# Two layer norms from one set of statistics, and fewer filler products, ahead of the first attention

**Profiler page.** The page is one execution under the profiler, slowest core; times in us unless marked ns, Lnnn a source line. Parts: engine busy times, 40 slices in busy tenths (PEclk is TensorE's granted clock), DMA queues, the critical chain, the costliest instruction groups (busy, mean ns, idle before and its releaser), DMA issues.

```text
span 1439.0 us, 24211 instructions
## 1 busy us (share of the span) xinstructions
PE 1347.7 (94%) x10108; PEld 1157.6 (80%) x10108; DVE 971.6 (68%) x1708; ACT 774.6 (54%) x1260; POOL 207.2 (14%) x103
## 2 busy tenths in 40 slices
PE   9999999999999799888799999789999999998898
PEld 8999533799633588687688999769899999987786
DVE  8745777745777767566677767776677767768454
ACT  3445888545788545454545554634445544436344
POOL 0110776100677200002001000001000000000100
PEclk9999999999999999999899999899999999999899
DMA  9456364135464213035233453064355555232200
GB/s 355 111 201 189 100 181 121 67 132 170 128 197 121 76 68 121 1 139 202 99 136 142 171 180 132 23 242 132 134 187 176 169 194 192 73 152 102 77 1 23
DMA packets 30836, 194.82 MB, mean 135 GB/s; under 512 B 4212, under 2 KB 4340, under 8 KB 14727
## 3 DMA queue, kind: packets, MB, share of 16 engines
q1 hardware_dynamic: 30726, 193.27, 39.6%
HBM read 183.03 MB, written 3.93 MB: 130 GB/s over the span
## 4 chain that ended last, share of the span: by engine, by line
PE 73%; DVE 15%; ACT 7%; POOL 3%; issue 2%; DMA 0%; DVEq 0%; SPq 0%; ACTq 0%
PE PS L358 56%; PE PS L978 6%; PE PS L987 5%; DVE WL L301 3%; PE PS L363 3%; POOL WK L1173 2%; PE PS L619 1%; PE PS L460 1%; POOL WL L308 1%; DVE WK L1790 1%; ACT WK L1765 1%; ACT WH L294 1%; DVE WK L1795 1%; ACT WK L1336 1%; DVE SM L535 1%
## 5 line engine op out<-in xcount | busy, mean ns | idle before, releaser
L301 DVE TENSOR_TENSOR WL<-w,WH 128x768 fp32r<-128x768 f32 x373 | 355.6, 965 | 205.9 <-ACT WH L294 203.2
L294 ACT ACTIVATE WH<-w 128x768 fp32r<-128x768 f32 x381 | 315.4, 840 | 256.5 <-PE PS L358 243.0
L358 PE MATMUL PS<-XS,WH 128*128 128x256 f32 x2292 | 422.3, 287 | 14.2 <-DVE XS L485 7.1
L358 PEld LDWEIGHTS PS<-XS,WH 128*128 128x128 f32 x2292 | 359.5, 192 | 18.5 <-issue 11.1
L358 PE MATMUL PS<-XS,WL 128*128 128x256 f32 x1146 | 326.2, 285 | 0.0
L358 PEld LDWEIGHTS PS<-XS,WL 128*128 128x128 f32 x1146 | 220.1, 192 | 0.0
L1111 DVE TENSOR_TENSOR WK<-PS,WK 128x1024 f32<-128x1024 f32 x128 | 156.6, 1223 | 55.5 <-ACT PS L1055 54.5
L1173 POOL TENSOR_TENSOR WK<-WK 128x1024 f32<-128x1024 f32 x64 | 152.6, 2387 | 207.8 <-ACT WK L1052 207.8
L358 PE MATMUL PS<-WH,GS 128*128 128x256 f32 x864 | 159.6, 283 | 4.6 <-issue 1.4
L1055 ACT ACTIVATE PS<-PS 128x1024 f32<-128x1024 f32 x128 | 129.4, 1011 | 34.3 <-PE PS L978 34.2
L358 PEld LDWEIGHTS PS<-WH,GS 128*128 128x128 f32 x864 | 134.6, 188 | 7.7 <-issue 4.5
(11 more groups left out here) (265 smaller groups left out, 2013.0 us busy)
## 6 DMA issues: line engine op xcount, KB each, us to landing
w<-f2W_in SPq DMA_DIRECT2D x40, 1152.0 KB, 5.4
w<-Wrel_in SPq DMA_DIRECT2D x12, 1152.0 KB, 7.5
WK<-qrep_in SPq DMA_DIRECT2D x16, 768.0 KB, 5.6
w<-f1Wi_in SPq DMA_DIRECT2D x8, 1152.0 KB, 5.3
w<-f1Wo_in SPq DMA_DIRECT2D x8, 1152.0 KB, 5.4
w<-f3Wqkv_in SPq DMA_DIRECT2D x6, 1152.0 KB, 15.1
RT<-qg_rows SPq DMA_DIRECT2D x16, 384.0 KB, 6.4
RT<-AS SPq DMA_DIRECT2D x32, 192.0 KB, 6.7
```

The costliest lines, as they stand in the source:

```text
L294: A.e.activation(w_hi(i), w_raw(i), ACT.Copy).then_inc(*hi("w", i))
L301: V.e.tensor_tensor(w_lo(i), w_raw(i), w_hi(i), ALU.subtract).then_inc(*lo("w", i))
L358: ins = T.e.matmul(o, l, r, start=i == 0 and first, stop=i == n - 1 and last, skip_group_check=lint)
```

**Starting point.**

| what | value |
|---|---|
| time, median of 3 runs | 1440.65 us (1436.98 to 1444.83) |
| the profiled execution's own time | 1440.82 us |
| its span | 1439.0 us |
| TensorE busy (PE) | 1347.7 us, 94% |
| VectorE busy (DVE) | 971.6 us, 68% |
| ScalarE busy (ACT) | 774.6 us, 54% |
| TensorE's share of the chain that ended last | 73% |
| filler records (L460), whole kernel | 156 |
| filler records between 505.2 and 515.6 us | 44 |

**Reference program.**

```python
def _layernorm(x, axis=-1, eps=1e-05):
    m = jnp.mean(x, axis=axis, keepdims=True)
    v = jnp.var(x, axis=axis, keepdims=True)
    return (x - m) / jnp.sqrt(v + eps)
...
        def _ln(x, g, b):
            m = jnp.mean(x, axis=-1, keepdims=True)
            v = jnp.mean((x - m) ** 2, axis=-1, keepdims=True)
            return (x - m) * jax.lax.rsqrt(v + LN_EPS) * g + b
        normed = _ln(hidden_states, g1, b1)
        scores = jax.nn.sigmoid(jnp.einsum('bld,d->bl', normed, Wr) + br)
...
        h = hidden_states + merged
...
    x = x + _L0_ffn_ref(_layernorm(x, axis=-1)[None], ...)[0]
```

**Modification.** The statistics of `x3` now serve both norms. With the variance v of a row and e = 1e-5, the once normed row has the variance v/(v+e), so the twice normed row is (x - m) / sqrt(v(1+e) + e*e). ScalarE makes this root first (scale 1.00001, bias 1e-10), then the root for the once normed rows. VectorE writes `HN` straight from `x3`, and writes the once normed rows `xn3` only behind its part of the copies out of the transposes. The second set of filler products is gone, and the first has 7 in place of 14.

```diff
-WARM = (14, 8, 8, 8, 8)
+WARM = (7, 8, 8, 8, 8)
...
         def adj_vec():
             V.e.memset(AhTt[:, 0:128], 0.0).then_inc(*vec("zero"))
+            V.e.memset(sm("eps2", 1), 1e-10).then_inc(*vec())
...
         def l0ffn_pe():
             warm("f0a", WARM[0])
-            warm("f0b", WARM[1])
...
         def l0ffn_act():
             A.wait_ge(vec, "xadd", 2)
             feed_act(fq + NPAIR - 1)
-            act_sqrt("f0a")
-            act_sqrt("f0b", ACT.Sigmoid)
+            fetch("f0a", ACT.Sqrt)
+            A.wait_ge(vec, "f0a", "moments", 1)
+            A.wait_ge(vec, "tiny")
+            A.e.activation(sm(("f0b", "rs"), 2), sm2(("f0a", "ag"), 2)[:, :, 1], ACT.Sqrt,
+                           bias=sm("eps2", 1), scale=1.00001).then_inc(*act("f0b", "sqrt"))
+            A.e.activation(sm(("f0a", "rs"), 2), sm2(("f0a", "ag"), 2)[:, :, 1], ACT.Sqrt,
+                           bias=col("eps")).then_inc(*act("f0a", "sqrt"))
+            fetch("f0bthen", ACT.Sigmoid)
...
         def l0ffn_vec():
             feed_vec(fq + NPAIR - 1)
-            vec_ln("f0a", x3, xn3, D)
-            vec_ln("f0b", xn3, HN, D, lambda m: V.wait_ge(vec, "f0a", m))
+            ag, once, twice = sm2(("f0a", "ag"), 2), sm(("f0a", "rs"), 2), sm(("f0b", "rs"), 2)
+            V.wait_ge(vec)
+            for m in range(2):
+                V.e.bn_aggr(ag[:, m, :], sm(("f0a", "st", m), 18)).then_inc(*vec("f0a", "moments", m))
+            V.wait_ge(act, "f0b", "sqrt")
+            V.e.reciprocal(twice, twice).then_inc(*vec())
+            V.wait_ge(vec)
+            for m in range(2):
+                V.e.tensor_scalar(HN[:, m, :], x3[:, m, :], ag[:, m, 0:1], twice[:, m:m + 1],
+                                  ALU.subtract, ALU.mult).then_inc(*vec("f0b", m))
+            V.wait_ge(act, "f0a", "sqrt")
+            V.e.reciprocal(once, once).then_inc(*vec())
+            V.wait_ge(vec)
             affine_vec("nT0", "f0g1", "f0b1")
+            for m in range(2):
+                V.e.tensor_scalar(xn3[:, m, :], x3[:, m, :], ag[:, m, 0:1], once[:, m:m + 1],
+                                  ALU.subtract, ALU.mult).then_inc(*vec("f0a", m))
```

**Predicted.** The prediction took TensorE's filler products to set the time where the change acts. Removing 15 products (30 records, 0.218 us each) saves 6.5 us: 1440.65 - 6.5 = 1434.2 us, range 1430.0 to 1438.8 us eight times in ten.

**Outcome.** Run time stayed within half a per cent, down by 0.4%.

The kernel takes 1432.8 us (median of 20 executions, 1427.08 to 1437.54) against 1438.37 us before (20 executions, 1433.58 to 1444.83). The ratio is 0.996 with a 95% interval of 0.9949 to 0.9972: faster by 5.6 us, or by 4.0 to 7.3 us with the interval. A single execution strays by more than the gain; the profiled one of after took 1437.31 us (span 1435.4 us), at the slow end of its kernel, so its span is only 3.6 us shorter than that of before.

What follows compares the result with a forecast made beforehand.

Steps and rivals of the forecast that it cites:

- the two must go together: Ahead of the transposes: with fillers cut but no new norm, the second normalisation would hold the transposes until 513.4 us.
- The fillers, not the norms, set the time: Ahead of the transposes: 44 filler records took 10.35 us, with normed rows ready over 2 us before the transposes could begin.
- The price of the removed products: TensorE's fillers: 0.218 us of full clock per record, so removing 15 products (30 records) saves 6.5 us.
- Rows from the place of the first norm: VectorE makes the twice normed rows from 508.18 us, ready at 508.8 and 509.45 us, about when the fillers end.
- ScalarE's load of the sigmoid's table: Follows the second root near 508.2 us, ends with its dummy call near 509.7, ahead of copies due near 510.4.
- The fillers end near 509.4 us: Ahead of the transposes: the remaining fillers end near 509.4 us, with the clock full from about 507.1 us.
- The once normed rows, made later, hide: Writing them later costs VectorE 1.27 us where it idled 1.66 us ahead of the next weight rest.
- The way to a slower kernel: After the transposes, the grant may fall to 0.50; 16 us at half speed costs 8 us, ending at 1442.

**Why the prediction was right, and where a step was off.**

**The main cause.** The change is 5.6 us faster (ratio 0.996, 0.9949 to 0.9972) because 15 filler products, TensorE work whose results nobody reads, left the path that TensorE alone had set. With the new norms and all 22 products kept, the kernel took 1440.0 us, a ratio of 1.0013 (0.9993 to 1.0032) to the kernel before: no gain. With 7 products and the old norms it was 3.0 us faster (ratio 0.9979, 0.9962 to 0.9996), and its chain of waits then ran through the second norm instead. The rest of the gain needed both: the fillers cut, and the rows ready early enough to use the room. The prediction had said that the two must go together. At equal mean granted clock (a straight line through the 103 executions of all six kernels, an estimate) the gains are 6.9 us for the change, 3.3 us for the cut fillers with the old norms, and 0.1 us for the new norms with all fillers.

**The fillers, not the norms, set the time.** The prediction read this from a chain that ran through 44 filler records, with the normed rows ready over 2 us before the transposes. This was right, and the kernel with the norms alone shows it: its rows were complete at 508.1 us and its transposes began at 514.95 us.

**The price of the removed products.** The prediction took 0.218 us of full clock a record, 6.5 us for 30 records. The traces give the same price in the changed kernel (3.06 us for 14 records) and with 14 products (6.08 us for 28), and the stretch is 6.5 us shorter once the moment of the clock's rise is put on equal footing. As a forecast of the whole kernel, 6.5 us was 0.9 us more than the median measured, within the interval of 4.0 to 7.3 us. The forecast time itself, 1434.2 us, stood on a median before of 1440.65 us from 3 executions, where 20 give 1438.37 us. So the start was 2.3 us too high and the gain 0.9 us too large, and the two errors partly cancel: the forecast lies 1.4 us above the measured 1432.8 us. Part of that nearness is luck. The 0.9 us goes with the clock: the 20 executions of the change had a mean grant of 0.9708, 35 of the kernel before had 0.9722, and at equal clock the gain is 6.9 us (6.1 to 7.7). Whether the change itself lowers the clock a little stays open: the 56 executions with the new norms average 0.9711 and the 47 with the old ones 0.9721, a difference of 0.0011 (0.0001 to 0.0021).

**Rows from the place of the first norm.** The prediction had the twice normed rows ready at 509.45 us; they were ready at 509.57 us. ScalarE's load of the sigmoid's table, with the small call behind it, was foreseen to end near 509.7 us and ended at 509.76 us. Both right, and both ahead of the copies.

**The fillers end near 509.4 us.** This step was off. They ended near 511.2 us. The prediction carried the clock's rise at 507.1 us over from the trace before, as if it belonged to the kernel. The work ahead does not fix it: in five executions with at least 7 products at this place, TensorE spent 1.6, 2.1, 2.6, 4.9 and 4.9 us of its fillers at 1.2 GHz ahead of the rise, and in each the same work had gone before. They are five kernels with one profile each, and no two profiles of the same kernel were compared; but the 20 executions of the changed kernel alone have mean grants from 0.967 to 0.977, the three slowest at 0.967 and the three fastest at 0.974 to 0.977. In the profiled execution of the change the low stretch was 3.3 us longer than in that of before and cost 1.7 us, so that this pair shows 4.8 us locally and not 6.5. The Trainium skill, "TensorE: Matmul & The Clock Gate", "What's actually happening", says that the activity monitor runs free of the kernel, so the number of slow products differs from run to run. These traces agree that it differs. The same section of the Trainium skill puts the variation of the moment at 500 ns either way; from the first transpose to the rise these five traces took 2.7, 3.2, 3.7, 6.0 and 6.0 us, a far wider spread, and the measurement decides.

**The once normed rows, made later, hide.** Right, nearly to the full: they took VectorE 1.26 us and made ScalarE wait 0.32 us for a bias behind them, while the chain stayed on TensorE.

**The way to a slower kernel.** The prediction feared that the clock would fall after the transposes, with less work ahead of the pause. It didn't in the profiled execution: in the changed kernel the grant is 1.00 from 511 us on, through the pause behind the transposes. The clock's risk lay in how late it rises, and 50 us further on, where it had fallen during an idle time of 2.43 us and made two groups of products 1.06 us longer than in the trace before. With one product in place of 7 it stayed at 0.50 until 516.7 us, and the 48 records behind the copies took 9.81 us in place of 7.12 us. Even so that kernel was 5.0 us faster than before (2.4 to 7.5), and the executions here can't tell it from the change.

**What to carry to other kernels.**

Filler products in program order are work like any other: as soon as they outlast the wait that they bridge, they are the critical path, and a chain of waits that passes through them says so. Count them against the moment when their successor's input is ready. Shortening the chain beside them brings nothing until they are cut, and cutting them brings only as much as that chain allows (3.0 us here, against 5.6 us for both).

Don't carry the moment of a clock change from one trace to a forecast as a fixed time. Price work at full clock, and put beside it half of what the low stretches of several traces differ by (here up to 3.3 us, so 1.7 us).

**What the runs showed of the hardware.**

TensorE's clock was granted at 0.50 (1.2 GHz) for 1.6 to 4.9 us of unbroken filler work, with the same four transposes and the same pause of 5.3 us ahead of it. Behind another idle time of 2.43 us, in code that no edit touched, two groups of products took 1.12 and 2.01 us in the trace of the change, where the grant had fallen during the pause, and 0.66 and 1.41 us in the trace before, where it fell later.

An idle time of 3.19 us on TensorE, behind 7 filler products, left the grant at 1.00, so the length of an idle time alone does not say whether the clock falls. After a single product and 2.47 us of idle time the grant, already at 0.50, stayed there for 9 us more, with TensorE at work for most of them.

Executions of one kernel differ by their mean granted clock: from 0.967 to 0.977 in the change, with times from 1437.5 to 1427.1 us.

A multiplication of 128 x 4 values on VectorE (`L1390`) took 3.40 us at its first call in the kernel after, from 559.22 us, while a GpSimd operation on 128 x 1536 values ran from 559.18 us for 3.42 us. The shortest of the six calls took 0.161 us. The same pair stands in all six traces. Whether the one held up the other was not tested.
